# An LSTM with a mixture of experts: all products of i and o in one PSUM column, f and g in two

### What does this kernel compute?

```python
def step(carry, xw_t):
    prev_h, prev_c = carry
    a = xw_t + prev_h @ Wh                       # (2, 1024)
    i = jax.nn.sigmoid(a[:, :Hdim])
    f = jax.nn.sigmoid(a[:, Hdim:2 * Hdim])
    o = jax.nn.sigmoid(a[:, 2 * Hdim:3 * Hdim])
    g = jnp.tanh(a[:, 3 * Hdim:])
    next_c = f * prev_c + i * g
    next_h = o * jnp.tanh(next_c)
    return ((next_h, next_c), next_h)
...
x = x + lstm(x)
s = sigmoid([x, cond] @ W_router.T)              # 8 scores, top 2 of s + router_bias
x = x + (shared_experts(x) / 2 + routed_experts(x, gates)) / 4
```

### What was edited?

The gates are stored in the order G, F, O, I. F and G keep the scan, over two columns: one for the low products and one for the high product with h_hi and the seed. I and O get every product (hi times h_hi, lo times h_hi, hi/4096 times h_lo: 12 a gate) in one column with the seed in it, and ACT reads that column itself. For this lo of I and O is no longer scaled by 4096, and `wh_small` holds their hi part divided by 4096. The seeds are staged times `unit`, with zeros in the columns beside them, and ACT's scale comes from a register. No product of a step clears its column; the seed copies overwrite both. DVE copies the seeds of G and F in one instruction after the c scan, those of O after `to1`, those of I after h_lo. The 26 operations of the router, before spread over both ends of a step's mixture work, stand one a step between the G and F seeds and `to1`, and four of them after the mixture work of steps 5, 8, 11 and 14. The split of x into parts moves from steps 60, 61 and 63 to steps 21, 23 and 26, but in the first tile.

```diff
-G, I, F, O = range(4)
-PARTS = 3
+G, F, O, I = range(4)
+PARTS = 2
+EARLY = 2
...
             def lstm(s):
...
-                act.wait_ge(s_sum, 5 * s + I_OF)
-                activation(fac[:, :, 1], last_of(i_sum), ACT.Tanh, scale=0.5).then_inc(s_scan, 1)
-
-                act.wait_ge(s_sum, 5 * s + O_OF)
-                activation(to[:], last_of(o_sum), ACT.Tanh, scale=0.5).then_inc(s_tanh, 1)
...
+                act.wait_ge(s_mulio, 2 * s + I_OF)
+                activation(fac[:, :, 1], i_sum, ACT.Tanh, scale=by_unit).then_inc(s_scan, 1)
+
+                act.wait_ge(s_mulio, 2 * s + O_OF)
+                activation(to[:], o_sum, ACT.Tanh, scale=by_unit).then_inc(s_tanh, 1)
...
-            def lstm(s):
+            def lstm(s, ch=None):
                 piece, at = s // HS, s % HS
 
-                dve.wait_ge(s_mul, 4 * s + F_OF)
+                dve.wait_ge(s_mul, 2 * s + F_OF)
                 summed(f_sum, F).then_inc(s_sum, 1)
-                dve.wait_ge(s_mul, 4 * s + G_OF)
+                dve.wait_ge(s_mul, 2 * s + G_OF)
                 summed(g_sum, G).then_inc(s_sum, 1)
-                dve.wait_ge(s_mul, 4 * s + I_OF)
-                summed(i_sum, I).then_inc(s_sum, 1)
 
                 dve.wait_ge(s_tanh, 3 * s + TF_OF)
                 v.scalar_tensor_tensor(addend[:, :, 2], tf, 1.0, c_now[:], ALU.add, ALU.mult).then_inc(s_scan, 1)
-                dve.wait_ge(s_mul, 4 * s + O_OF)
-                summed(o_sum, O).then_inc(s_sum, 1)
 
                 dve.wait_ge(s_scan, 3 * s + 3)
...
-                v.tensor_copy(gi_xw, of_gi(seeds[:, piece % 2, at, 0:F * HC]))
+                v.tensor_copy(gf_seed, seeds[:, piece % 2, at, 0:O * HC, :].rearrange("p (q c) j -> p q (c j)", c=HC))
+                if ch is not None and ROUTER_AT <= s < ROUTER_AT + ROUTER - len(BETWEEN):
+                    router(router_at(s), ch)
                 dve.wait_ge(s_tanh, 3 * s + TO_OF)
                 v.tensor_scalar(to1[:], to[:], 1.0, LO, ALU.add, ALU.mult).then_inc(s_own, 1)
+                v.tensor_copy(parts[O], seeds[:, piece % 2, at, O * HC:I * HC, :].rearrange("p c j -> p (c j)"))
...
-                v.tensor_copy(f_xw, seeds[:, piece % 2, at, F * HC:O * HC]).then_inc(s_seeded, 1)
+                if at == HS - 1:
+                    dve.wait_ge(s_staged, piece + 2)
+                v.tensor_scalar(c_now[:], cs[:, :, 2], 0.5, None, ALU.mult)
 
                 dve.wait_ge(s_own, 2 * s + 2)
                 v.scalar_tensor_tensor(h_lo, h_hi, -LO, by_batch(h_now), ALU.mult, ALU.add).then_inc(s_hlo, 1)
 
-                ins = v.tensor_scalar(c_now[:], cs[:, :, 2], 0.5, None, ALU.mult)
+                v.tensor_copy(parts[I], seeds[:, piece % 2, at, I * HC:GATES, :].rearrange("p c j -> p (c j)")).then_inc(s_seeded, 1)
...
+            def one_column(q, blocks):
+
+                for m, c in blocks:
+                    w = slice((q * KC + m) * P, (q * KC + m + 1) * P)
+                    for part, half in ((wh_lo[:, c, w], 1), (wh_hi[:, c, w], 1)):
+                        mm(copies(q, m, LOW_COPIES)[:, :, :, 1], part, hh[:, c, half:half + 1, :].broadcast_to([P, LOW_COPIES, B]),
+                           start=False, stop=False, skip_group_check=True)
+
+            def and_low(q, n):
+
+                for m in range(KC):
+                    for c in range(KC):
+                        w = slice(((q - O) * KC + m) * P, ((q - O) * KC + m + 1) * P)
+                        last = mm(copies(q, m, n)[:, :, :, 1], wh_small[:, c, w], hh[:, c, 0:1, :].broadcast_to([P, n, B]),
                                   start=False, stop=True, skip_group_check=True)
                 return last
...
             def lstm(s, tile):
+                blocks = [(m, c) for m in range(KC) for c in range(KC)]
                 pe.wait_ge(s_hhi, s + 1)
+                low(F)
                 low(G)
-                low(I)
-                if s:
-                    pe.wait_ge(s_seeded, 2 * s - 1)
-                elif tile:
-                    pe.wait_ge(s_seeded, 2 * TS - 1)
-                low(F)
+                one_column(O, blocks[:EARLY // 2])
 
                 pe.wait_ge(s_hlo, s + 1)
                 high(F, 1).then_inc(s_mul, 1)
                 high(G, HIGH_COPIES).then_inc(s_mul, 1)
-                high(I, 1).then_inc(s_mul, 1)
                 if s:
-                    pe.wait_ge(s_seeded, 2 * s)
+                    pe.wait_ge(s_seeded, s)
                 elif tile:
-                    take_back(pe, s_seeded, 2 * TS)
-                low(O)
-                high(O, HIGH_COPIES).then_inc(s_mul, 1)
+                    take_back(pe, s_seeded, TS)
+                one_column(I, blocks)
+                and_low(I, 1).then_inc(s_mulio, 1)
+                one_column(O, blocks[EARLY // 2:])
+                and_low(O, 1).then_inc(s_mulio, 1)
```

More of the change, by code:

```diff
@@ L41 @@
 RC = HR // P
-F_OF, G_OF, I_OF, O_OF, C_OF = 1, 2, 3, 4, 5
+F_OF, G_OF, C_OF = 1, 2, 3
+I_OF, O_OF = 1, 2
 TF_OF, TO_OF, TC_OF = 1, 2, 3
@@ L78, with router_at @@
 LO_OF = {SCALES + 3 + i: i for i in range(2 * NW)}
-SPLIT_HI, SPLIT_LO = 60, (61, 63)
+SPLIT_HI, SPLIT_LO = (60, 21), ((61, 63), (23, 26))
 STAGE_AT = 6
+ROUTER, ROUTER_AT = 26, 4
+BETWEEN = (5, 8, 11, 14)
 EDGE = {0: 2, 1: 3, TS - 1: 3}
+def router_at(s):
+    return s - ROUTER_AT + sum(b < s for b in BETWEEN)
 def cond_resid_kernel(nc, xT, condT, wx, wh, bT, wr, rb, sw1, sw3, sw2, rw1, rw2, eye, iota, outT):
@@ L96, in cond_resid_kernel @@
         up_sh, up_rt, acc_lg, xw_next = (bank(n) for n in ("up_sh", "up_rt", "acc_lg", "xw_next"))
[L98 to L101, removed]
         def beside(q, n, at=BESIDE):
             return gates[:, q * BANK + at:q * BANK + at + n]
[L107 to L111, removed]
+        parts = [beside(q, HC * PARTS, 0) for q in range(4)]
+        i_sum, o_sum = (parts[q].rearrange("p (c j) -> p c j", j=PARTS)[:, :, PARTS - 1] for q in (I, O))
+        gf_seed = gates.rearrange("p (q n) -> p q n", n=BANK)[:, 0:O, 0:HC * PARTS]
+        g_sum, f_sum = (beside(q, HC * PARTS) for q in (G, F))
+        tf = beside(F, HC, BESIDE + 32)
+        fac, cs = (beside(I, HC * 3, BESIDE + 32 * j).rearrange("p (c j) -> p c j", j=3) for j in (0, 1))
+        tc = beside(I, HC, BESIDE + 64)
         xw_first = [xw_next[:, 0:TT], up_rt[:, 0:TT]]
@@ L127, in cond_resid_kernel @@
         wh_lo = sb("wh_lo", [P, KC, H4], F16)
+        wh_small = sb("wh_small", [P, KC, 2 * D], F16)
         wx_part = [sb("wx_hi", [P, KC, H4], F16), sb("wx_lo", [P, KC, H4], F16)]
@@ L148, in cond_resid_kernel @@
         tops, s_wh, s_wx, s_xin = scale[:, 0, :], scale[:, 3, 0:1], scale[:, 3, 1:2], scale[:, 3, 2:3]
-        sc = sb("sc", [P, 6])
-        unit, one_unit, half_lo, s_wh_lo, wh_g, wh_g_lo = (sc[:, j:j + 1] for j in range(6))
+        sc = sb("sc", [P, 7])
+        unit, two_unit, to_tanh, half_lo, s_wh_lo, wh_g, wh_g_lo = (sc[:, j:j + 1] for j in range(7))
         xw_scale = sb("xw_scale", [P, 2])
@@ L160, in cond_resid_kernel @@
         h32 = sb("h32", [P, 2, HS, HC])
-        seeds = sb("seeds", [P, 2, HS, GATES])
+        seeds = sb("seeds", [P, 2, HS, GATES, PARTS])
         part_fac = sb("part_fac", [P, HC, PARTS])
@@ L197, in cond_resid_kernel @@
         s_hhi, s_hlo = sem("h_hi_ready"), sem("h_lo_ready")
-        s_mul, s_sum, s_tanh = sem("f_g_i_o_multiplied"), sem("f_g_i_o_c_summed"), sem("f_o_c_tanh")
-        s_scan, s_seeded = sem("scan_operands_ready"), sem("f_o_seeds_in_place")
+        s_mul, s_mulio, s_sum, s_tanh = sem("f_g_multiplied"), sem("i_o_multiplied"), sem("f_g_c_summed"), sem("f_o_c_tanh")
+        s_scan, s_seeded = sem("scan_operands_ready"), sem("i_seeds_in_place")
         s_piece, s_staged, s_added = sem("piece_of_steps_done"), sem("piece_staged"), sem("h_added_to_x")
@@ L251, in _ @@
             g.partition_all_reduce(wtop[:, 0:1], wmax[:, 0:1], P, RMAX).then_inc(s_top, 1)
+            pool.wait_ge(s_added, 1)
+            g.tensor_tensor(x_new[:, 0, 0:B], x_sb[:, 0, NTOK:NTOK + B], x_sb[:, 0, NTOK + B:NTOK + 2 * B], ALU.add).then_inc(s_added, 1)
             pool.wait_ge(s_xwc0, MC + 1)
-            take_back(pool, s_added, 2)
+            take_back(pool, s_added, 3)
             def stage(q, first):
-                g.tensor_copy(seeds[:, q % 2, :, :].rearrange("p s g -> p (s g)"), xw[:, first]).then_inc(s_staged, 1)
-            stage(0, slice(GATES, (HS + 1) * GATES))
+                g.tensor_tensor(seeds[:, q % 2, :, :, 1].rearrange("p s g -> p (s g)"), xw[:, first],
+                                unit.broadcast_to([P, HS * GATES]), ALU.mult).then_inc(s_staged, 1)
             def piece(q, tile):
@@ L302, in _ @@
             act.wait_ge(s_scale, 4)
[L303 to L306, removed]
+            for dst, src, by in ((wh_hi[:, :, 0:D], wh_sb[:, :, 0:D], wh_g), (wh_times_lo[:, :, 0:D], wh_sb[:, :, 0:D], wh_g_lo),
+                                 (wh_hi[:, :, D:H4], wh_sb[:, :, D:H4], s_wh),
```

(163 more changed lines are left out.)

11 lines of the change are left out of this document (2 added, 9 removed).

### Where does the old version spend its time?

One profiled execution on the slowest core, in us unless ns is written; L12 is line 12 of the kernel. 1 busy time (PEld: TensorE's weight loads), 2 busy tenths in 40 slices (PEclk: granted clock), 3 DMA queues, 4 the chain that ended last, 5 costly groups with the idle time before them and its releaser, 6 DMA issues. The chain is left out here.

```text
span 1951.2 us, 96897 instructions
## 1 busy us (share of the span) xinstructions
PE 1604.1 (82%) x37476; PEld 1394.5 (71%) x37476; DVE 1711.8 (88%) x15318; ACT 793.7 (41%) x5544; POOL 110.7 (6%) x409
## 2 busy tenths in 40 slices
PE   7888888888888888888888888888888888888888
PEld 6777777777777777777777777777777777777777
DVE  7899898898988989898898988989899898988984
ACT  3554344443434444344343434444344343444431
POOL 0000000000000000000000000000000000000000
PEclk9999999999999999999999999999999999999999
DMA  6000000000000000000000000000000000000000
GB/s 240 3 3 3 4 6 3 6 3 3 6 3 6 3 3 6 3 6 3 6 3 4 6 3 6 3 3 6 3 6 3 6 3 3 6 3 6 3 4 7
DMA packets 7232, 19.93 MB, mean 10 GB/s; under 512 B 1136, under 2 KB 5616, under 8 KB 5872
## 3 DMA queue, kind: packets, MB, share of 16 engines
q1 hardware_dynamic: 6768, 13.73, 1.9%
HBM read 11.63 MB, written 2.10 MB: 7 GB/s over the span
## 5 line engine op out<-in xcount | busy, mean ns | idle before, releaser
L692 PE MATMUL gates<-hh,wh_lo 128*128 128x24 f16 x16384 | 748.2, 184 | 334.9 <-DVE hh L602 331.8
L692 PEld LDWEIGHTS gates<-hh,wh_lo 128*128 128x128 f16 x16384 | 550.5, 96 | 540.4 <-DVE hh L602 537.1
L699 PE MATMUL gates<-hh,wh_hi 128*128 128x4 f16 (+1 forms) x16384 | 671.6, 173 | 0.0
L572 DVE TENSOR_TENSOR_SCAN gates<-part_fac,gates 128x12 f32<-128x12 f32 x4096 | 567.8, 180 | 114.2 <-PE gates L699 107.3
L315 ACT ACTIVATE gates<-gates 128x4 f32<-128x4 f32 x1024 | 161.8, 158 | 977.6 <-DVE gates L572 977.5
L699 PEld LDWEIGHTS gates<-hh,wh_hi 128*128 128x128 f16 x16384 | 555.1, 96 | 0.0
L325 ACT ACTIVATE to<-gates 128x4 f32<-128x4 f32 x1024 | 177.3, 173 | 130.1 <-DVE gates L572 18.4
L599 DVE TENSOR_SCALAR to<-to 128x4 f32<-128x4 f32 x1024 | 174.0, 170 | 50.8
L585 DVE SCALAR_TENSOR_TENSOR addend<-gates,c_now 128x4 f32<-128x4 f32 x1024 | 167.7, 164 | 31.2
L591 DVE TENSOR_TENSOR_SCAN gates<-gates,addend 128x12 f32<-128x12 f32 x1024 | 194.9, 190 | 0.0
L318 ACT ACTIVATE addend<-gates 128x8 f32<-128x8 f32 x1024 | 182.0, 178 | 0.0
(11 more groups left out here) (133 smaller groups left out, 1602.5 us busy)
## 6 DMA issues: line engine op xcount, KB each, us to landing
rw_sb<-rw SPq DMA_DIRECT2D x2, 2048.0 KB, 21.8
sw_sb<-sw SPq DMA_DIRECT2D x3, 1024.0 KB, 12.7
outT<-osb SPq DMA_DIRECT2D x16, 128.0 KB, 2.1
x_sb<-xT SPq DMA_DIRECT2D x1, 1920.0 KB, 9.0
wh_sb<-wh SPq DMA_DIRECT2D x1, 1024.0 KB, 4.8
wx_sb<-wx SPq DMA_DIRECT2D x1, 1024.0 KB, 6.5
x_sb<-xT SPq DMA_DIRECT2D x1, 128.0 KB, 4.6
eye_sb<-eye SPq DMA_DIRECT2D x1, 64.0 KB, 5.3
```

Source lines behind the costliest of these rows:

```text
L572: return v.tensor_tensor_scan(dst, part_fac[:].rearrange("p c j -> p (c j)"), parts[q], 0.0, ALU.mult, ALU.add)
L692: mm(copies(q, m, n)[:, :, :, 0], wh_lo[:, c, (q * KC + m) * P:(q * KC + m + 1) * P], hh[:, c, 1:2, :].broadcast_to([P, n, B]), start=(m = ...
L699: last = mm(copies(q, m, n)[:, :, :, 0:2], wh_hi[:, c, (q * KC + m) * P:(q * KC + m + 1) * P], hh[:, c, :, :].rearrange("p (r j) b -> p r ...
```

### How long did it take before?

| | before |
|---|---|
| median of 3 runs | 1951.15 us (1951.01 to 1952.81) |
| time of the profiled execution | 1953.03 us |
| its span in the trace | 1951.2 us |
| PE busy, instructions | 1604.1 us (82%), 37476 |
| DVE busy, instructions | 1711.8 us (88%), 15318 |
| ACT busy, instructions | 793.7 us (41%), 5544 |
| POOL busy, instructions | 110.7 us (6%), 409 |
| mean granted clock of TensorE | 0.995 of full speed |

### What did the forecast say?

The prediction took the recurrence to bound the kernel: 1024 steps of 1.84 us. A gain of 0.03 to 0.04 us a step, 31 to 41 us in all, with about a microsecond of setup change, gave 1914 us (1888 to 1943).

### Did it help?

Change in run time: -2.4%.

The changed kernel took 1906.1 us (median of 4 runs, 1904.1 to 1907.1) against 1951.9 us for the kernel before in the same comparison: a ratio of 0.9763, 95% interval 0.9752 to 0.9775. The span of the profiled execution is 1902.3 us where it was 1951.2.

A forecast was written before the change was run, and what follows sets the result against it.

The forecast's parts named there:

- The chain of steps bounds the kernel: Whole kernel: a step repeats every 1.84 us, and 1024 such steps are 1,884 of the 1,951 us.
- The high products can start at 0.50 us after h_hi: PE in each step: ten products before the wait; h_lo ends at 0.44, plus 0.06 frees the high products.
- The shorter scans may add a little: DVE scans in each step: eight elements add a little to the 31 to 41 us gain; no size given.
- i's side gives 0.03 us: I gate: its scan leaves the path, twelve products replace four; last reaches ACT at about 1.20, was 1.23.
- o's side is nearly as long as the rest: O gate: tanh starts 1.45, reaches DVE 1.64; to1 and seed copy, 0.08 each, allow h_hi at 1.80; i's side 1.81.
- Eight more products fit in PE's idle time: PE in each step: eight more products, 0.2 us, fit in its idle time.
- Busy steps do not become longer: DVE: it loses two scans and router operations move into its wait, so busy steps should not lengthen.
- The way to a slower kernel: O side: at 0.028 us a product its tanh starts 0.08 later, h_hi ends at 1.88, kernel about 1992 us.

### Why was the prediction right, and in which step it was off?

The forecast was 1914 us (1888 to 1943) from 1951; the changed kernel takes 1906. The main cause of the gain is that the high products of f and g start 33 ns earlier in each of 1024 steps, because 10 products instead of 12 stand ahead of the wait for h_lo and because h_lo itself is 17 ns earlier. Putting two more products of o ahead of that wait, with nothing else changed, brought the time to 1939.1 us, 33 of the 44.6 us between the two kernels as measured there. The remaining 12 us stayed in that run; its trace has them between f's scan and the scan that makes c, 601 ns a step against 612, where scans go over 8 elements instead of 12. That share is read from the rows; no run changed the width of the scans alone, or the place of the router operations.

- *The chain of steps bounds the kernel, and 1024 steps carry the difference.* Right: the step went from 1834 to 1788 ns in the median, and 46 of the 49 us of the spans lie between the first step and the last.
- *The high products can start at 0.50 us after h_hi.* This step failed, and it is the term that was mis-sized: they start at 0.475. I took h_lo to stay where it was, to end at 0.44. It ends at 0.42, because the tanh of o comes 91 ns earlier once o's scan is gone, so that `to1` (o's tanh plus one) no longer holds up h_now (h in fp32), on which h_lo waits. When the seed copy of f was moved ahead of h_hi in the kernel before, `to1` came earlier against h_hi, and h_lo moved from 278 to 253 ns after it (the kernel as a whole took 1969.8 us, since the copy then stands in h_hi's way). With the old h_lo, its end at 440 ns and the 53 from there to the first weight load would free the high products at 493, so I put 15 of the 33 ns down to the two products less and 18 to the earlier h_lo; this is an estimate from those rows. An operation that was off the path set when another could start, and the change uncovered that.
- *The shorter scans may add a little.* They did, and it is a term of its own: the tanh of f comes 9 ns sooner after its scan, a fifth of the gain of a step, and that of g 13 ns sooner.
- *i's side gives 0.03 us: the tanh of i moves from 1.23 to 1.20.* It moved to 1.17, for the most part because its products start 25 ns sooner than I had worked out. That twelve products stand in for the scan was right: in the changed kernel the tanh of i starts 201 ns after the last of them, in the kernel before it started 34 ns after the end of its scan. But the leaving scan is not itself the gain: the tanh of i ends 66 ns after that of g in both kernels, started 86 ns after it and lasting 158 before, and 76 after it and lasting 168 now. What the column of i does is to let its products stand behind the wait. With the three columns kept and half of i's low products moved there, f's scan started 35 ns earlier too, but i then waited for its scan, and the kernel took 1965.4 us, slower than before.
- *A path that the prediction left out.* It added up i's side and o's side and put f's at nothing. f's scan, its tanh, the addend and c's scan is the path that decides in the changed kernel: c's scan starts 34 ns after the addend ends, and i's side is about 3 ns shorter. Nothing in the prediction had shown that the two would come out nearly equal; that its sum by i's side came close is in part luck.
- *o's side is nearly as long as the rest (1.80 against 1.81).* In kind right, in size a little off: it had 13 ns of slack. Its tanh starts at 1.42, not at 1.45, while the 0.19 us from there to `to1` are 0.21. With no product of o ahead of the wait its tanh starts 41 ns later, o's side becomes the limit, and the time is 1931.4 us.
- *Eight more products fit in PE's idle time.* Right for the typical step: PE still waits 0.26 us for h_hi in it. In the step after the first of each tile they did not fit: products of the mixture with 384 columns still held PE, and the high products of f and g started at 0.61 us.
- *Busy steps do not become longer.* Wrong for three of 64. Router steps lost up to 0.15 us, but the step after the first of a tile grew by 0.10 us and the last two by 0.08 each, and the two sums cancel. In the first of these the trace shows PE still at work on the mixture, in the other two one stand-alone semaphore instruction more on DVE, at 0.11 us; no run tried these causes.
- *The way to a slower kernel, products at 0.028 us each.* It did not come: in the changed kernel they are issued 25 ns apart with 2, 4, 24 or 28 columns. The Trainium skill says the same of the spacing, in "TensorE: Matmul & The Clock Gate", section "Back-to-back issue gap": an issue floor of about 25 ns for 1 to 64 columns. The trace agrees.

### What carries over to other kernels?

In a recurrence, find the wait that the longest chain passes, and count what stands ahead of it in the queue: two products of 25 ns moved behind it were worth 33 us over 1024 steps, while 32 products grown to 40 cost nothing in the typical step and 0.1 us in one of 64. A reorder needs the other branches to keep up: here i's scan had to go for the early start to pay. When one of two chains is shortened, look at which operations of the other wait for it by a semaphore, as h_lo did through `to1`, add up every path that ends in the same wait, and try the neighbours of a balance point on both sides: here they were 25 and 33 us away.

### What did the runs show of the hardware?

- Two DVE operations of 128x4 or 128x8 without a wait between them start 65 to 80 ns apart although each lasts 150 to 170 ns. One that waits for the other by a semaphore starts about 34 ns after its end, so some 0.11 us later than a free one. The Trainium skill says in "VectorE: DVE Perf Modes", section "The DRAIN you can't avoid", that a semaphore after each of a row of copies costs nothing extra. For the semaphore that is set the trace agrees: h_now sets one, and the operation behind it starts 69 ns after it. It is the wait that costs: h_now, where it waits for `to1`, starts 86 ns after h_hi, and 65 to 76 where that wait is over before.
- A stand-alone semaphore instruction takes a place in DVE's queue: five or six in a row at a tile's end start 0.11 us apart.
- The first weight load after a wait is followed by the second after 15 ns and by the third 29 or 30 later, the others are 25 ns apart. So a queue that has waited gets about 5 ns back: the high products start 33 ns earlier, the last of f's 37.
- The tanh of i starts 76 ns after that of g and takes 168 ns, or 86 ns after it and takes 158, and ends at the same distance behind it, 66 ns. In all six traces the ends are 63 to 69 ns apart wherever the starts are 73 to 86 apart. When two reads of ACT come so close, the end, not the start, is what to compare.
